# Reordering ScalarE's high halves and a GpSimd gather in a two-layer CIN kernel

## The diff under test

In each phase ScalarE does high halves 4 and 5, with the copy of the fourth rot tile between them, before relu1; relu1 is followed by the sums of layer one. On GpSimd one gather per phase, which stood between low halves 3 and 5, stands before low half 3.

```diff
@@ gpsimd, group(i)
                 add_products(i, 0)
+                gathers(0, 2, 3)
                 low(i, 0, 3)
-                gathers(0, 2, 3)
                 pool.wait_ge(row_ready, 2 * i + 6)
                 low(i, 0, 5)
...
                 add_products(i, 1)
+                gathers(1, 3, 4)
                 low(i, 1, 3)
-                gathers(1, 3, 4)
                 low(i, 1, 5)
                 store_group(i + 2)
@@ scalar, phase(i, k)
                 high(i, k, 3)
+                high(i, k, 4)
+                copy_rot(i, k, 3)
+                high(i, k, 5)
                 if not last:
                     relu1(i, k + 1)
-                high(i, k, 4)
-                high(i, k, 5)
-                copy_rot(i, k, 3)
-                if not last:
                     sum1_begin(i, k + 1)
                     sum1_end(i, k + 1)
                 high(i, k, 7)
```

## The computation

```
e  = stack(tbl_f[ids[:, f]] for f in 0..31)              # 1024 x 32 x 64
x1 = relu(einsum('bhd,bmd,ohm->bod', e, e, W1) + b1)     # 128 rows
x2 = relu(einsum('bhd,bmd,ohm->bod', x1[:, :64], e, W2) + b2)
z  = sum(concat([x1[:, 64:], x2], axis=1), axis=-1)      # 1024 x 192
h  = relu(concat([z, dense_ctx]) @ W_top1 + b_top1)
y  = relu(h @ W_top2 + b_top2) @ W_top3
```

## Baseline

| | |
|---|---|
| time, median of 3 runs | 2119.76 us (2117.84 to 2121.41) |
| profiled execution, time / span | 2122.57 us / 2120.9 us |
| TensorE matmul busy | 2052.1 us (97%) |
| VectorE busy | 1984.4 us (94%) |
| ScalarE busy | 1685.1 us (79%) |
| GpSimd busy | 1517.5 us (72%) |
| VectorE's wait for the rot copy (L496 <- ACT rot_ps L606) | 23.1 us |
| DMA engines, share by twentieths of 1015 to 1080 us, two digits each | 99 99 99 99 81 35 72 01 58 99 99 99 99 99 99 97 06 80 11 79 |

### Profiler output for the unedited kernel

The page is one execution under the profiler, slowest core; times in us unless marked ns, Lnnn a source line. Parts: engine busy times, 40 slices in busy tenths (PEclk is TensorE's granted clock), DMA queues, the critical chain, the costliest instruction groups (busy, mean ns, idle before and its releaser), DMA issues.

```text
span 2120.9 us, 27203 instructions
## 1 busy us (share of the span) xinstructions
PE 2052.1 (97%) x6876; PEld 1292.6 (61%) x6876; DVE 1984.4 (94%) x915; ACT 1685.1 (79%) x4942; POOL 1517.5 (72%) x832
## 2 busy tenths in 40 slices
PE   4999999999999999999999999999999999999998
PEld 2566666666666666666666666666666666666654
DVE  3999999999999999999999999999999999999991
ACT  2788888878878878878878878878888888888873
POOL 5678778778777778777778778778777777776430
PEclk9999999999999999999999999999999999999999
DMA  7778878778877777877877877877877877877840
GB/s 215 217 190 219 220 190 216 219 190 215 224 193 211 218 191 212 228 192 207 223 193 206 231 193 204 226 193 202 232 194 201 232 191 199 238 196 194 227 106 0
DMA packets 124049, 426.66 MB, mean 201 GB/s; under 512 B 25554, under 2 KB 25938, under 8 KB 115715
## 3 DMA queue, kind: packets, MB, share of 16 engines
q1 hardware_dynamic: 92562, 322.24, 48.3%
q0 software_dynamic: 31472, 104.25, 26.6%
HBM read 195.97 MB, written 12.60 MB: 98 GB/s over the span
## 4 chain that ended last, share of the span: by engine, by line
PE 63%; POOL 16%; issue 15%; ACT 2%; DVE 2%; DMA 2%; SPq 0%; POOLq 0%; DVEq 0%; ACTq 0%
PE ps L688 51%; POOL z_low L338 13%; PE ps L666 10%; POOL zs L330 1%; POOL gates L318 1%; DVE z L496 1%; ACT ps L560 1%; ACT z_high L592 1%; DMA rot<-field_rows 1%; PE ps L777 1%; DVE z L448 0%; DMA x_arr<-x 0%; POOL gathered L303 0%; DVE z_low L457 0%; SPq L225 0%
## 5 line engine op out<-in xcount | busy, mean ns | idle before, releaser
L338 POOL TENSOR_TENSOR z_low<-z,z_high 128x2048 fp32r<-128x2048 f32 x128 | 589.7, 4607 | 264.3 <-ACT z_high L592 241.0
L303 POOL DMA_INDIRECT gathered<-in_table,row_no x256 | 595.9, 2328 | 60.3 <-issue 53.9
L592 ACT ACTIVATE z_high<-z 128x2048 fp32r<-128x2048 f32 x320 | 606.8, 1912 | 38.2 <-DVE z L496 38.1
L560 ACT ACTIVATE ps<-ps,b_sb 128x64 f32<-128x64 f32 x2048 | 598.6, 321 | 10.0 <-PE ps L688 9.9
L496 DVE TENSOR_TENSOR z<-x_arr,rot_ps 128x2048 f32<-128x2048 f32 x256 | 573.6, 2282 | 23.1 <-ACT rot_ps L606 23.1
L496 DVE TENSOR_TENSOR z<-x_arr,rot 128x2048 f32<-128x2048 f32 x256 | 574.3, 2284 | 7.7 <-DMA x_arr<-x 7.7
L688 PE MATMUL ps<-z_high,w_high 128*128 128x512 f32 x1280 | 487.1, 461 | 31.5 <-POOL z_low L338 30.7
L560 ACT ACTIVATION_READ_ACCUMULATOR ps<-ps,b_sb 128x1 f32 x2048 | 496.1, 242 | 0.0
L457 DVE TENSOR_TENSOR z_low<-z,z_high 128x2048 fp32r<-128x2048 f32 x192 | 443.7, 2311 | 32.8 <-ACT z_high L592 30.9
L666 PE MATMUL ps<-z,w_sb 128*128 128x512 f32 x1024 | 461.9, 594 | 6.3 <-ACT ps L560 4.4
L688 PE MATMUL ps<-z,w_sb 128*128 128x512 f32 x1024 | 461.4, 593 | 0.7 <-DVE z L496 0.7
(11 more groups left out here) (53 smaller groups left out, 1182.6 us busy)
## 6 DMA issues: line engine op xcount, KB each, us to landing
rot<-field_rows SPq DMA_DIRECT2D x256, 512.0 KB, 6.2
x_arr<-x SPq DMA_DIRECT2D x128, 512.0 KB, 6.1
x_arr<-x SPq DMA_DIRECT2D x256, 256.0 KB, 7.0
zs<-z POOLq DMA_DIRECT2D x64, 1024.0 KB, 11.6
fields<-field_rows SPq DMA_DIRECT2D x63, 512.0 KB, 10.3
leftover<-field_rows SPq DMA_DIRECT2D x64, 256.0 KB, 3.9
z_parts<-leftover POOLq DMA_DIRECT2D x63, 256.0 KB, 3.8
field_rows<-gathered POOLq DMA_DIRECT2D x62, 128.0 KB, 2.5
```

The source lines that it names most:

```text
L303: pool.indirect_dma_start(gathered[:, j * D:(j + 1) * D], None, table, bass.IndirectOffsetOnAxis(ap=row_no[:, part, n:n + 1], axis=0)).the ...
L338: pool.tensor_tensor(z2_low[:, LOW_SLOT[p], :, :], z[:, SLOT2[p], :, :], z2_high[:, HIGH_SLOT[p], :, :].bitcast(F32), op=ALU.subtract).the ...
L560: last = act.activation(ps[rows, half, at:at + D], ps[rows, half, at:at + D], ACT.Relu, bias=bias[rows, :], accum_out=sums[rows, e:e + 1])
L592: act.activation(z2_high[:, HIGH_SLOT[p], :, :], z[:, SLOT2[p], :, :], ACT.Copy).then_inc(high_ready, 1)
```

## Timing with the edit

The kernel now needs 0.85% more time.

The changed kernel takes 2137.82 us (median of 4 runs, 2134.49 to 2139.7) against 2119.16 us (4 runs): a ratio of 1.0085, 95% interval 1.0068 to 1.0103. It is slower by some 19 us where 22 us of gain were forecast. The profiled execution after has a span of 2132.8 us; it is the shortest of the four (2134.49 us).

The account below looks back on a forecast made before the run. TensorE was taken to bound the kernel, busy 2052.1 of 2120.9 us. A gain of 0.4 us x 62 phases = 25 us, partly lost to jitter, say 22, gave 2098 us, range 2087 to 2124.

Parts of the forecast that it names:

- TensorE stands 0.5 us a phase for GpSimd's low half of product 3, and no more than that can be won: Before TensorE's pair-3 matmuls: it waits 0.5 us in each of 64 phases, 30.7 us in all, which caps the gain.
- The chain named for it: Low half 3 waits for high half 3, layer-two sums, high half 1 and VectorE; it can move forward by 0.5 us.
- The step that failed: On VectorE: starting high half 4 and the rot copy earlier gains up to 0.8 us a phase, moving the chain 0.5 us.
- VectorE's only regular waits: On VectorE: regular waits are only about 0.5 us for high half 4 and 0.35 us for the rot copy.
- GpSimd's gather of 3.0 us just fits ahead of low half 3: On GpSimd: the moved gather fills the 3.7 us idle, ending near 1014.7 against a low half wanted at 1014.8.
- The way to the slower side: Relu1 5.6 us later delays x1's spread; landing 1 us later still costs VectorE 1.2 us a phase: 2145 us; slower 0.14.
- The reason given for it: Against a late x1 spread: the DMA engines are nearly idle in that stretch, so landings should rather be quicker than 7.0 us.

## Looking back

### Why the prediction was wrong

In short: nothing was gained because the waits that went were not on the loop that sets the phase, and some 19 us were lost (2137.82 us against 2119.16) mainly because in 24 of 60 phases GpSimd started its low half of product 3 late by 0.7 us, 17 us in all. A product is split into a high half, rounded by ScalarE, and a low half, subtracted by GpSimd for products 3 and 5 ("low half 3", "low half 5") and by VectorE for others.

**TensorE stands 0.5 us a phase for GpSimd's low half of product 3, and no more than that can be won: right as far as the runs go.** It is 30.7 us in all, and shortening the loop that sets it did bring 19 us, with 15.5 us of the wait left. No run won more. The chain named for it (low half 3 on high half 3, this on the layer-two sums, these on high half 1, and that on VectorE) is part of the loop too.

**The step that failed: VectorE's waits for high half 4 and the rot copy (about 0.5 and 0.35 us a phase) set the pace, so removing them moves the chain forward by up to 0.5 us.** They did go: the wait for the rot copy fell from 23.1 us to 0. But VectorE's busy time rose by 53 us, and the phases that were not late stayed at 31.7 us. Behind these waits stands VectorE's product of fields and rot, which has both operands in SBUF and does not advance while GpSimd subtracts: it ended 2.15 us after GpSimd's low half 5 in each of the 62 phases before, and does so after, wherever it starts. The forecast took "VectorE's only regular waits" from the list of waits; this one was in the duration of an instruction, 3.09 us where the same instruction takes 2.28 us elsewhere. The real loop runs over GpSimd's low half 3, TensorE's matmuls of product 3, GpSimd's low half 5, that product, product 1, high half 1, the layer-two sums and high half 3. Its steps add up to 31.65 us before and 31.62 after. With low half 5 computed for only half of its columns in the kernel before (the rest of the tile keeps old values), all of VectorE's waits for ScalarE kept, the kernel took 2100.14 us instead of 2119.26; with ScalarE's new order alone, those waits gone, it took 2120.5.

**GpSimd's gather of 3.0 us just fits ahead of low half 3, with 0.1 us to spare: it fits in 36 phases, by more than was said, and not in 24 of 60.** Mostly it takes 1.85 us there and leaves about 1.5 us. What was missed is that the 3.7 us of idle time also served as slack for a GpSimd that comes late. With the whole change GpSimd waits 61 us for landed gathers and stores ahead of the copy that makes its row numbers, 3 us before (when it waited 59 us for gathers at another place, ahead of its stores). A short wait there costs nothing. But the copy ended in every phase with a product of VectorE, and where the rows land too late for one it ends with the next, 2.20 us on. Against 1.46 or 1.60 us of idle time that makes low half 3 late by 0.7 us. 23 of the 24 late phases are of this kind, and the 24 together make 17 us, the main cause of the measured loss of some 19 us. Both halves are needed for it: with ScalarE's order alone GpSimd waits 69 us for landings, the copy is late in 27 phases, and no phase is long (2120.5 us); with the gather's new place alone it waits 3 us and one phase is long (2120.91 us).

**The way to the slower side was the late spread of x1 (SyncE's copies of x1 over the partitions, which start when relu1 is done), with the landing on time as the question for VectorE: the right suspect, the wrong victim.** The spread did land faster, 5.2 us instead of 7.0, and VectorE's waits for it fell from 7.7 to 4.6 us. The reason given for it was weak: the DMA engines were not nearly idle in that stretch but busy to 0.43 from 1030.5 to 1037.5 us before. The price was paid by others: GpSimd's 128 KB stores took 4.3 us instead of 2.5. With relu1 put back ahead of high half 4 and all else of the change kept, they took 3.5 us, GpSimd's waits ahead of its row numbers were 3 us again and the time 2119.69 us. That the spread's traffic itself delays the stores and gathers, rather than the loads that SyncE issues behind it, is the reading of the landings; it was not separated.

### What to carry to other kernels

Before pricing a wait of VectorE, compare the durations of one instruction across its places in the timeline: if it is longer where it overlaps a GpSimd operation and always ends a fixed time behind it, that overlap is an edge of the critical loop, and an earlier start only makes the bar longer. Close the loop over one period and check that its steps add up to the period; a wait that does not lie on it is worth nothing. And an engine's idle time ahead of a critical operation is slack for its late arrivals: before filling it, look at what else in the same change makes that engine late, and in what steps. Here a landing some tenths of a microsecond late cost GpSimd a whole VectorE product, 2.20 us, and 1.5 us of slack did not cover that where 3.7 had.

### What the runs showed of the hardware

- Held up by GpSimd, a VectorE product of 128 x 2048 fp32 elements with both operands in SBUF ended 2.14 to 2.16 us after GpSimd's subtraction did. VectorE's own low half that overlaps GpSimd's low half 3 in the changed kernel does the same (2.15 to 2.16 us, 63 phases); products with one operand in PSUM kept their 2.28 us.
- The other way round, GpSimd's copy of 128 x 4 int32 from SBUF to SBUF ended 0.04 to 0.05 us behind the end of a VectorE instruction with both inputs in SBUF, in each of 59 phases before and after. It took 0.20 us where it started just ahead of that end, and up to 2.33 us elsewhere.
- GpSimd's issue of a gather ended 0.85 to 0.97 us behind the end of such a VectorE instruction, in all 215 gathers before and 213 after between 200 and 1900 us. So its duration says where it started: 2.9 to 3.0 us when that was 2.0 us ahead of that end, 1.8 us at 0.9 us, 0.95 us at 0.1 us. The moved gather starts 0.9 us ahead of one (1.85 us) and in the long phases 1.7 us (2.63 us); the group's mean fell from 2328 to 2124 ns.
- GpSimd's subtraction took 4.6 us for 2048 columns and 2.44 us for 1024.
